# Raw rows turned in place of normalised rows, with weights centred on the chip and the deviation applied later

**Trace summary.** The page is one execution under the profiler, slowest core; times in us unless marked ns, Lnnn a source line. Parts: engine busy times, 40 slices in busy tenths (PEclk is TensorE's granted clock), DMA queues, the critical chain, the costliest instruction groups (busy, mean ns, idle before and its releaser), DMA issues.

```text
span 194.3 us, 3856 instructions; the slowest of 8 cores (190.8 to 194.3 us)
## 1 busy us (share of the span) xinstructions
PE 176.6 (91%) x1342; PEld 138.0 (71%) x1342; DVE 122.6 (63%) x539; ACT 85.6 (44%) x209; POOL 62.1 (32%) x96
## 2 busy tenths in 40 slices
PE   7859999999889998999798999999798989998794
PEld 7849888786457875858576855575587757686693
DVE  1005879688796987787865556458464776893321
ACT  0322366574354899571453622320515274554310
POOL 3104380211190080810363702001022488873100
PEclk9996999999999999999999999999999999999999
DMA  7865999999830000000000000000000000000001
GB/s 146 165 231 142 283 234 373 295 337 342 307 140 0 3 0 2 3 0 0 0 0 3 2 5 0 0 0 0 0 3 0 2 0 3 0 5 0 0 3 54
DMA packets 5747, 14.99 MB, mean 77 GB/s; under 512 B 2528, under 2 KB 4192, under 8 KB 5216
## 3 DMA queue, kind: packets, MB, share of 16 engines
q1 hardware_dynamic: 5440, 14.33, 24.9%
q10 hardware_dynamic: 288, 0.41, 0.6%
HBM read 14.48 MB, written 0.26 MB: 76 GB/s over the span
## 4 chain that ended last, share of the span: by engine, by line
PE 59%; DVE 13%; ACT 8%; POOL 7%; DMA 6%; issue 3%; SPq 1%; DVEq 0%; ACTq 0%
PE general_psum L1045 10%; PE general_psum L1030 10%; PE score_psum L1045 8%; DMA w<-in_w 6%; PE general_psum L1037 6%; POOL prob_rows L509 5%; PE general_psum L1307 4%; PE score_psum L1291 4%; DVE prob_rows L766 3%; ACT prob_rows L605 3%; PE score_psum L1037 2%; PE score_psum L1066 2%; PE general_psum L1052 2%; PE general_psum L1243 2%; PE score_psum L1167 2%
## 5 line engine op out<-in xcount | busy, mean ns | idle before, releaser
L456 POOL TENSOR_TENSOR rstd<-var_eps,minus_half 128x1 f32<-128x1 f32 (+1 forms) x18 | 10.7, 595 | 66.9 <-DVE var_eps L727 66.9
L509 POOL TENSOR_TENSOR prob_rows<-prob_rows,peak 128x512 f32<-128x512 f32 x24 | 24.3, 1039 | 10.3 <-DVE peak L766 10.0
L1030 PE MATMUL general_psum<-const,prob_rows 128*128 128x128 f32 x194 | 26.6, 276 | 1.0 <-POOL prob_rows L509 0.5
L1030 PEld LDWEIGHTS general_psum<-const,prob_rows 128*128 128x128 f32 x194 | 21.6, 141 | 6.6 <-issue 5.9
L766 DVE CUSTOM_DVE_ANT_0 prob_rows<-score_psum,mask 128x128 f32<-128x128 f32 x98 | 21.5, 285 | 3.3 <-PE score_psum L1189 1.9
L1052 PE MATMUL general_psum<-ones 128*128 128x128 f32 x120 | 19.9, 303 | 1.0 <-POOL ones L442 1.0
L621 ACT ACTIVATE probs<-general_psum 128x512 f32<-128x512 f32 x32 | 17.8, 600 | 6.8 <-PE general_psum L1030 6.6
L1052 PEld LDWEIGHTS general_psum<-ones 128*128 128x128 f32 x120 | 17.4, 214 | 3.0 <-issue 1.6
L539 ACT ACTIVATE zT<-general_psum 128x256 f32<-128x256 f32 x20 | 7.6, 382 | 18.4 <-PE general_psum L1030 15.2
L1045 PE MATMUL score_psum<-wm,zT 128*128 128x512 f32 x32 | 14.6, 597 | 0.0
L517 POOL TENSOR_TENSOR prob_rows<-prob_rows,inverse 128x512 f32<-128x512 f32 x8 | 8.2, 1040 | 15.5 <-DVE inverse L862 15.3
(11 more groups left out here) (227 smaller groups left out, 360.0 us busy)
## 6 DMA issues: line engine op xcount, KB each, us to landing
wm<-in_wm SPq DMA_DIRECT2D x1, 3072.0 KB, 26.9
w1o<-in_w1o SPq DMA_DIRECT2D x1, 2560.0 KB, 17.7
w1q<-in_w1q SPq DMA_DIRECT2D x1, 1280.0 KB, 15.9
w3f<-in_w3f SPq DMA_DIRECT2D x1, 1280.0 KB, 17.8
w1f<-in_w1f SPq DMA_DIRECT2D x1, 840.0 KB, 18.6
w<-in_w SPq DMA_DIRECT2D x1, 832.0 KB, 26.9
w<-in_w SPq DMA_DIRECT2D x1, 768.0 KB, 12.2
rows<-in_rows SPq DMA_DIRECT2D x1, 652.0 KB, 11.0
```

What stands on the lines that cost most here:

```text
L509: G.tensor_tensor(part, part, spread(top[:, a * 4:a * 4 + 4], P), ALU.subtract).then_inc(rows_lowered[s], 1)
L1030: ins = T.transpose(bank[:, b * P:b * P + P], source[:, b * P:b * P + P], ident)
```

**Starting point.**

- time, median of 2 runs: 207.13 us (206.94 to 207.33)
- the profiled execution's own time: 196.08 us
- its span, slowest core: 194.3 us (cores 190.8 to 194.3)
- TensorE busy: 176.6 us, 91%
- VectorE, ScalarE, GpSimd busy: 122.6, 85.6, 62.1 us
- mean granted TensorE clock, slowest core: 0.991
- chain that ended last: PE 59%, DVE 13%, ACT 8%, POOL 7%, DMA 6%, issue 3%

**Computes.**

```python
def _layernorm(x, axis=-1, eps=1e-05):
    m = jnp.mean(x, axis=axis, keepdims=True)
    v = jnp.var(x, axis=axis, keepdims=True)
    return (x - m) / jnp.sqrt(v + eps)
...
    x = x + L0_xattn(_layernorm(x), ctx)          # 16 heads, relu projections, residual on ref
    x = x + L0_ffn(_layernorm(x))                 # best of 8 low-rank updates by a gate
    x = x + L1_xattn(_layernorm(x), ctx, itok)    # 16 latent heads with rotation, window mask
    x = x + L1_ffn(_layernorm(x))                 # rmsnorm, 16-head self attention, rmsnorm, 8 experts
    x = x + L2_xattn(_layernorm(x), ctx, mask)    # one head: softmax(z @ ctx.T / 16) @ ctx
    x = x + L2_ffn(_layernorm(x))                 # x @ binarised W.T + bias
    x = x + L3_xattn(_layernorm(x), ctx, mask)    # 32 heads, 8 groups, causal
    x = x + L3_ffn(_layernorm(x))                 # (relu(x @ ternary W1.T))**2 @ ternary W2.T
```

**Patch.** Where the kernel turned z, it now turns the raw rows of x (in layer 1's second norm the raw residual rows), as soon as they are updated; only the first norm and z for its other uses stay. Subtracting the mean of a row is moved to the other factor: five sets of weights and, for layer 2, the turned context are centred over the 256 features on the chip, by a matmul with ones (`mean_of`) and a VectorE operation (`centre`); the binarised weights of layer 2 are centred by a row sum. The factor 1/deviation is applied to rows behind the product: as the scale of the score rows for layers 1, 2 and 3, as a scale in copies, rotation tables, gates and routing for the feed-forward parts, and squared in the last store. The weights ln1 and ln2 are multiplied into weights and a copy. Masks change sign. The orders of all engines are set anew, and WARM holds 39 fillers in place of 68.

```diff
-WARM = {('0 zT', 0): 17, ('0 ref', 0): 7, ('0 k', 0): 2, ('0 ref rows', 0): 1, ('0 v', 1): 1, ('prep sel',): 1,
-        ('0f sel', 1): 1, ('0f mod', 1): 1, ('1f rows', 0): 2, ('1f s', 0, 0): 3, ('1f qk', 1): 1, ('1f ao', 0, 0): 1,
-        ('3 v', 0): 3, ('1f t', 1, 1, 0): 2, ('1f out', 1): 2, ('1f m', 0, 0): 1, ('3 v', 1): 1, ('1f m', 1, 1): 4,
-        ('2f out', 0): 1, ('2 zT', 1): 2, ('2 s', 1, 0): 1, ('2 t', 1, 0): 4, ('3 s', 0, 0): 2, ('2f zT', 1): 1,
-        ('2f out', 1): 1, ('3 zT', 1): 1, ('3 ao', 1, 1): 3, ('3 o', 1): 1}
+WARM = {('0 zT', 0): 17, ('0 ref', 0): 7, ('0 k', 0): 2, ('1f qk', 0): 1, ('1f o', 0): 6, ('2 s', 0, 0): 2,
+        ('3 zT', 0): 1, ('3 s', 1, 0): 1, ('3f h', 1): 2}
...
-NORMS = ["0", "0f", "1", "1f", "2", "2f", "3", "3f"]
+NORMS = ["0", "0f", "1f"]
+DEFERRED = {"1", "2", "3"}
+ENTERS = {"1": ("0f mod",), "1f": ("1 out",), "2": ("1f moe",), "2f": ("2 av", 0), "3": ("2f out",), "3f": ("3 out",)}
...
-                V.tensor_scalar(var_eps[s][:, 0:1], mean_var[s][:, 1:2], EPS, None, ALU.add).then_inc(power_in[s], 1)
-                if tag == "1f":
-                    step(("weighted", s), V.scalar_tensor_tensor(out=hrow[s][:, :], in0=x[s][:, :], scalar=mean_var[s][:, 0:1],
-                                                                 in1=R["ln1"], op0=ALU.subtract, op1=ALU.mult))
+                V.tensor_scalar(var_eps[s][:, 0:1], mean_var[s][:, 1:2], EPS, SCALE[tag] ** -2 if tag in DEFERRED else 1.0, ALU.add, ALU.mult)\
+                    .then_inc(power_in[s], 1)
 
             def normalised(s, tag, source):
                 vec.wait_ge(power_out[s], nth(POWERS, tag))
-                if tag == "1f":
-                    after("weighted", s)
-                    V.tensor_scalar(hrow[s][:, :], hrow[s][:, :], rstd[s][:, 1:2], None, ALU.mult).then_inc(rows_ready[s], 1)
                 V.tensor_scalar(z[s][:, :], source[s][:, :], mean_var[s][:, 0:1], rstd[s][:, 0:1], ALU.subtract, ALU.mult)\
                     .then_inc(z_ready[s], 1)
...
+            def centre(job, w, out, n, negated):
+
+                bank = filled(vec, *job)
+                mean = repeat(bank[:, 0:w.shape[1] // n], n)
+                V.scalar_tensor_tensor(out=heads(out, n), in0=mean, scalar=(1.0 if negated else -1.0) / WIDTH, in1=heads(w, n),
+                                       op0=ALU.mult, op1=ALU.subtract if negated else ALU.add).then_inc(emptied(*job), 1)
...
+                if layer in DEFERRED and g == 0:
+                    vec.wait_ge(power_out[s], nth(POWERS, layer))
+                scale, worst = (rstd[s][:, 0:1], 3e38) if layer in DEFERRED else (-SCALE[layer], -3.0 * MASKED)
                 turned_before(vec, s, layer, g)
                 n = 1 if layer == "2" else GROUP
                 for i in range(n):
                     own = slice(i * P, (i + 1) * P)
-                    ins = V.tensor_tensor_reduce(out=out[:, own], in0=bank[:, own], in1=mask[:, :], scale=-SCALE[layer], scalar=-3.0 * MASKED,
+                    ins = V.tensor_tensor_reduce(out=out[:, own], in0=bank[:, own], in1=mask[:, :], scale=scale, scalar=worst,
                                                  op0=ALU.add, op1=ALU.min, accum_out=top[:, i:i + 1])
...
-                elif stage == "z":
-                    normalised(s, layer, x)
+                elif name == "3f z":
+                    vec.wait_ge(power_out[s], nth(POWERS, "3f"))
+                    step(("late", s), V.tensor_scalar(late_var[s][:, :], rstd[s][:, 0:1], rstd[s][:, 0:1], late, ALU.mult, ALU.mult))
...
+            def mean_of(job, w, n=KB):
+
+                bank = free_bank(*job)
+                cols = w.shape[1] // n
+                for at in range(0, cols, 512):
+                    wide = min(512, cols - at)
+                    for b in range(n):
+                        ins = T.matmul(bank[:, at:at + wide], ones[:, :], w[:, b * cols + at:b * cols + at + wide], start=(b == 0), stop=(b == n - 1))
+                done(ins, *job)
...
-                elif name == "1f zT":
-                    bank = free_bank(name, s)
-                    pe.wait_ge(rows_ready[s], 1)
-                    done(turn_rows(bank, hrow[s]), name, s)
-                elif stage == "zT":
-                    bank = free_bank(name, s)
-                    if name == "0 zT":
-                        pe.wait_ge(loaded["const"], 16)
+                elif name == "0 zT":
+                    bank = free_bank(name, s)
+                    pe.wait_ge(loaded["const"], 16)
                     pe.wait_ge(z_ready[s], nth(NORMS, layer))
                     done(turn_rows(bank, z[s]), name, s)
+                elif stage == "zT":
+                    bank = free_bank(name, s)
+                    if layer == "0f":
+                        pe.wait_ge(x_summed[s], 1)
+                    else:
+                        enters, *part = ENTERS[layer]
+                        moved(pe, enters, s, *part)
+                    done(turn_rows(bank, x[s]), name, s)
...
+                    moved(pe, "ctx mean", s)
                     moved(pe, "2 zT", s)
                     for b in range(KB):
-                        ins = T.matmul(bank[:, 0:P], zT[s][:, b * P:b * P + P], cxT[s][:, b * P:b * P + P], start=(b == 0), stop=(b == KB - 1))
+                        ins = T.matmul(bank[:, 0:P], zT[s][:, b * P:b * P + P], cxT_mid[s][:, b * P:b * P + P], start=(b == 0), stop=(b == KB - 1))
...
-                    pe.wait_ge(loaded["w1"], 16)
+                    moved(pe, "prep c dq")
...
-                    pe.wait_ge(loaded["w1f"], 16)
+                    moved(pe, "prep c in")
                     moved(pe, "1f zT", s)
-                    done(blocks_out(bank, W1F["down_kq"], P, zT[s], 1), name, s)
+                    done(blocks_out(bank, W1F["first"], 2 * P, zT[s], 1), name, s)
...
-                    pe.wait_ge(rows_ready[s], 2)
-                    done(turn_rows(bank, hrow[s]), name, s)
+                    moved(pe, "1f out", s)
+                    done(turn_rows(bank, hres[s]), name, s)
```

More of the change, by code:

```diff
@@ L45 @@
 GROUP = 8
-ROW_NAMES = [("b_v", WIDTH), ("ln1", WIDTH), ("ln2", WIDTH), ("bias2", WIDTH), ("b_o", WIDTH),
+ROW_NAMES = [("b_v", WIDTH), ("bias2", WIDTH), ("b_o", WIDTH),
              ("router_b", EXPERTS), ("center", N_SEL), ("slope", N_SEL)]
@@ L59 @@
 W1O_NAMES = [("uvT", H1 * KVC), ("o", H1 * WIDTH)]
-W1F_NAMES = [("down_kq", KB * P), ("up", 3 * P + WIDTH), ("rope_k", KB * P), ("o", KB * WIDTH),
+W1F_NAMES = [("ln1", KB), ("ln2", KB), ("first", KB * 2 * P), ("up", 3 * P + WIDTH), ("o", KB * WIDTH),
              ("router", KB * EXPERTS)]
@@ L111 @@
     ('0 ask', 0), ('0 z', 0), ('0 ask', 1), ('0 k', 0), ('0 z', 1), ('0 s', 0, 0), ('0 k', 1), ('0 s', 0, 1),
[14 rows of a table removed]
[15 rows of a table added]
 ]
 ACT_ORDER = [
[18 rows of a table removed]
[17 rows of a table added]
 ]
 POOL_ORDER = [
[7 rows of a table removed]
[7 rows of a table added]
 ]
 WIDE_JOBS = {"0 s": 2, "1f s": 2, "3 s": 2}
-SCORE_JOBS = {"0 s", "1 s", "1f s", "2 s", "3 s", "1 q", "1f rows", "1f gu", "3f h", "prep query", "prep out"}
-NO_JOB = {"masks", "prep 2", "prep 3", "0f gate", "0f pick", "1f res", "1f h ask", "1f route", "1f gate", "store"}
+SCORE_JOBS = {"0 s", "1 s", "1f s", "2 s", "3 s", "1 q", "1f rows", "1f gu", "3f h", "prep query", "prep out", "prep c fc"}
+NO_JOB = {"masks", "prep 2", "prep 3", "prep ln", "0f gate", "0f pick", "1f res", "1f h ask", "1f route", "1f gate", "store"}
 TWO_JOBS = {"0 t", "1 t", "1f t", "3 t", "1 qT"}
@@ L237, in program @@
         cos_sin_kT = const[:, at_kT:at_kT + 2 * P]
+        at_f = width(CONST_NAMES[:[n for n, _ in CONST_NAMES].index("cos_f")])
+        cos_sin_f = const[:, at_f:at_f + 2 * RD]
         causal = sb("causal", P)
@@ L263, in program @@
         tA, tB = (sb_each(n, WIDTH) for n in ("tA", "tB"))
-        hres, headsT, hrow = tA, tA, tB
+        hres, headsT, cxT_mid = tA, tA, x_in
         big = sb_each("big", 2048)
@@ L272, in program @@
         var_eps, rstd = sb_each("var_eps", 2), sb_each("rstd", 2)
-        square_sum = sb_each("square_sum", 1)
+        square_sum, z_length, late_var, var4 = (sb_each(n, 1) for n in ("square_sum", "z_length", "late_var", "var4"))
+        rope_f = sb_each("rope_f", 2 * RD)
         small, lone = sb_each("small", 6 * 8), sb_each("lone", 5)
@@ L522, in _ @@
                 elif name in ("2f z", "3 z"):
-                    tag, bias = name.removesuffix(" z"), R["bias2" if name == "2f z" else "b_o"]
-                    pool.wait_ge(z_ready[s], nth(NORMS, tag))
+                    layer, bias = name.removesuffix(" z"), R["bias2" if name == "2f z" else "b_o"]
+                    filled(pool, f"{layer} zT", s)
                     G.tensor_tensor(x[s][:, :], x[s][:, :], bias, ALU.add).then_inc(x_biased[s], 1)
@@ L550, in _ @@
                 if name == "prep sel":
-                    copy_out((name,), sel_const[:, :], lambda bank: bank[:, 0:SELW])
+                    bank = filled(act, name)
```

(114 more changed lines are left out.)

30 lines of the change are left out of this document (14 added, 16 removed), and 120 rows, old and new, of tables (ACT_ORDER, DVE_ORDER, PE_ORDER, POOL_ORDER).

**Estimate beforehand.** The prediction took TensorE to bound the kernel where the change acts. From 207.1 us it added 5.5 us for averaging and took off 9.7 us for removed links, giving 202.9 us, range 198.5 to 207.5 us.

**After the run.** New time over old: 1.0124, so slower.

The changed kernel takes 197.13 us (median of 21 runs, 195.0 to 213.31) where the kernel before takes 195.16 us (median of 20, 193.41 to 219.19): ratio 1.0124, 95% interval 1.0089 to 1.0158, so 1.2% slower. The 207.13 us in the table of before came from two executions; in executions of such a time some cores show a granted clock near 0.88, and the ratio rests on the others, which lie at 193.4 to 196.7 us for the kernel before. The forecast as a ratio was 202.9/207.1 = 0.980.

A forecast was written before the change was run, and what follows sets the result against it.

The forecast's parts named there:

- 4.2 us that had been forecast as a net: Whole kernel: 9.7 us returned by removed links, less 5.5 us paid for averaging matmuls, taking 207.1 to 202.9 us.
- TensorE bounds this kernel where the change acts.: Body from 27.5 to 184 us: TensorE is busy 146.1 of 156.5 us, some 137 us of the body real work.
- VectorE trades ten z operations for centring of about the same length.: On VectorE, ten z operations go and centring of about the same length comes; no net time was added.
- strongest counter-case: Links already covered, later scaling moves the wait to score rows, averaging paid in full: 212.6 us; slower by over 2%, 0.09.
- Averaging costs about 5.5 us, all on TensorE.: Added matmuls averaging weights, 1,640 columns over two blocks, 3,280 in all, cost about 5.5 us on TensorE.
- The links that go return 9 to 11 us.: Norm chains: raw rows turn about 2.3 us earlier; five to eight places return some 9 to 11 us in all.
- The base.: The time of the kernel before from which the forecast started, 207.1 us.

**Why the prediction was wrong, point by point.**

The forecast was 2% faster (ratio 0.980); measured was 1.2% slower (1.0124, interval 1.0089 to 1.0158).

**The main cause.** Applying the deviation later was done by giving the score operations of layers 1, 2 and 3 their scale from a column of per-row values in place of a constant. Each of these VectorE operations on 128 columns then took 347 ns in place of 285, and they followed each other every 0.27 us in place of 0.21; there are 98 on a core. With the constant put back alone the changed kernel took 193.19 us in place of 197.13, ratio 0.9945 (0.9897 to 0.9992), and a typical core 187.6 in place of 191.3 us. With the column form added alone to the old kernel, holding the same constant, it took 197.88 against 194.48 us, ratio 1.0178 (1.0138 to 1.0219). So a typical core gained 191.2 - 187.6 = 3.6 us by all the rest of the change (raw turns, averagings, new orders, fewer fillers), near the 4.2 us that had been forecast as a net; this one operand took all of it back. The kernel's own time, that of its slowest core, was even then only 0.5% below before, which is the second cause.

**The second cause, which turns no change into a slowdown.** A typical core of the changed kernel (191.3 us) equals one of before (191.2 us); the mean slowest core went from 192.6 to 195.2 us, and the kernel's time is that of its slowest core. The change took two weight rows out of the broadcast load of bias rows, 652 to 396 KB. With 416 unused columns put back, the ratio fell from 1.0124 to 1.0041 (1.0014 to 1.0068), and the cores over 2 us above the typical one fell from 30 to 6 in 100. With the two rows taken out of the old kernel's load alone, that kernel took 194.13 us against 193.43, ratio 1.0031 (1.0009 to 1.0053): the old order suffers less. The changed kernel issued its ternary weights as late as 19.7 us on some cores, the kernel before at 17.6 at the latest (one profiled execution each). The two causes were not undone together; if their points add, the rest of the change would lie near 0.986 (an estimate, 1.0124 - 0.0179 - 0.0083).

How a late load costs a core can be read from the profiled execution. The new order has TensorE average the selection weights near 22 us. On core 6 it does so without a wait; on core 7 it waits 2.2 us for the load, and the granted clock falls behind the wait. TensorE on core 7, and the busy times from 26 to 30 us there:

```profile
24.05 0.73 PE L1135 MATMUL general_psum<-w0f,ones 128*128 128x136 f32 x4 [2.19 <-DMA w0f<-in_w0f]
24.62 1.58 PE L1088 MATMUL general_psum<-const,prob_rows 128*128 128x128 f32 x8
26.13 2.09 PE L1124 MATMUL score_psum<-big,zT 32*128 32x256 f32 x16
```

```profile
26.00:30.00 4.00, 4.00 (x37) 2.91 (x40) 1.71 (x2) 1.15 (x3) 3.62 (x6) 0.70 1.26 211
```

The 16 records of score matmuls take 2.09 us there and 1.15 us on core 6 at a full clock, so the 2.2 us wait grows: the first update of x comes at 33.94 us on core 7 and at 30.18 on core 6, and the last at 192.03 and 188.22, the same 3.8 us apart. But this one load is not the cause by itself. Issued ahead of the mask loads, the kernel took 196.85 us, ratio 1.0116 (1.0063 to 1.017); with its averaging later in the orders 198.32 us, ratio 1.0092 (1.0023 to 1.0162). Both times cores waited for later loads in its place. The kernel before had such cores too: its slowest, core 1, waited 2.3 us for layer 0's weights. The Trainium skill, page TensorE: Matmul & The Clock Gate, section "HAM oscillation — how this bites in real kernels", says that a wait for a DMA can send TensorE back to half rate for the work behind it, in a kernel whose waits are of about 3 to 5 us. This trace agrees, with a wait of 2.2 us and a mean clock of 0.70 in those 4 us.

**"TensorE bounds this kernel where the change acts."** This step failed. TensorE's 146.1 busy us of 156.5 in the body were read as the limit, and VectorE, with 110.1, got no term for longer score operations. But the stretches differ. From 60 to 80 us on core 0 VectorE was busy 16.7 of 20 us before and 19.6 after, TensorE 19.0 and 19.3; in the changed kernel VectorE ran without idle time from its first masked score row of layer 1 to stream 0's update. That it was VectorE that held the stretch is shown by the constant scale, which takes nothing from TensorE: layer 1's attention up to that update fell from 33.65 to 31.94 us, where before it took 30.44 (core 0). Leaving five averagings out gave 0.7 us there. What made the rest of the growth is open; in this stretch also stand the preparation of the ternary weights (2.5 us on VectorE) and the binarised ones, now ahead of stream 1's score rows, a placing that was not tried by itself. In layer 3's attention the column cost 2.0 us (24.53 us with it, 22.50 without, 24.46 before, core 2).

**"VectorE trades ten z operations for centring of about the same length."** The prediction let the new work on VectorE cancel to nothing. The term was mis-sized by leaving out the scale: VectorE's busy time grew by 7.6 us, 5.8 of them in the score operations. The prediction did name the later scaling as its strongest counter-case, but as a wait for the power that would move from the turns to the score rows, priced with the averaging. The wait was not the price; the column form cost as much where its values were ready from the start.

**"Averaging costs about 5.5 us, all on TensorE."** As durations the matmuls cost that (eight of 256 columns took 3.47 us after, 3.45 before), but the term does not add to the end. With five of the six averagings left out (3,008 of 3,280 columns) the kernel took 197.55 us, ratio 1.0172 (1.0066 to 1.0279), a typical core 192.0 us. The averaging of the ternary weights had filled a wait for VectorE: without it TensorE stood still for 3.3 us in place of 1.2 ahead of the turn of layer 1's new x, and the granted clock had a mean of 0.67 in the 4 us around its restart. What the averagings would cost under a VectorE that isn't full was not measured.

**"The links that go return 9 to 11 us."** The direction holds for the net, and the size of the term is not shown. With the constant scale a typical core gained 3.6 us where 9.7 - 5.5 = 4.2 had been forecast, but the two terms were not confirmed one by one, and the averagings did not cost their 5.5 us; so the agreement of the net may be luck. Stream 1 took 47.78 us in place of 51.96 through layer 1's feed-forward part and stream 0 53.17 in place of 51.98 (core 0), with the streams interleaved in another way. The new orders and the 29 fillers fewer stay unseparated from the raw turns.

**The base.** The forecast in microseconds started from 207.1, the time of two executions. The median over 20 runs is 195.16 us. This shifts the forecast's microseconds, not its ratio.

**What stays open.** Why a smaller broadcast load makes one core of a pair (0 and 1, 2 and 3, and so on) issue a later load after the other: 4.1 to 7.1 us apart in the old kernel with the narrow load, 1.3 to 2.3 us in the old kernel as it was, 0.9 to 2.1 us in the changed kernel with the load widened. These are one profiled execution each, and with the narrow load it is not always so: in the changed kernel two of the four pairs were 0.7 and 1.2 us apart, the others 4.9 and 5.1. Open is also why the old order loses less by it (0.3%) than the new one (0.8 points).

**What to carry to other kernels.**

When a factor is moved from a tile to a later operation, look at the form of the operand that it gets there. Here a constant turned into a per-row column made the instruction longer (347 ns against 285), and of the count of instructions times the difference, 5.8 us, about two thirds came through to the end, in the stretches where that engine was full. Read the busy share of each engine in the stretch where the change lands, not over the body. In a kernel whose time is the slowest of eight cores, compare a typical core and the slowest core apart: they can have different causes; here the loads of the first microseconds acted on the slowest alone. Before striking work that nothing waits for, see whether it fills a wait: here the averaging of weights did.

**What the runs showed of the hardware.**

- On VectorE the masked score operation, 128 columns from PSUM with a row minimum, took 285 or 286 ns with a constant scale (four kernels) and 346 to 351 ns with a column scale (six kernels). The Trainium skill, page DVE: scalar operands, raw-bit mode, write accounting and state across instructions, section "1. Scalar operands", says that a bf16 scale read by pointer costs the same as an fp32 one; no run here has a bf16 scale.
- A broadcast load narrowed from 652 to 396 KB spread the cores apart: the issue of a later load ranged over 14.3 to 17.6 us before and over 13.0 to 20.3 us with this alone (one profiled execution each, eight cores).
- With 3,008 columns of matmuls taken out, the granted clock fell on nearly all cores (below 0.995 on 91 in 100, against 15 in the changed kernel), and a typical core got 0.7 us slower. In the profiled execution TensorE had stood still for 3.3 us on every core, where it stood still for 1.2 us with the matmuls in place.
